# A gated cross-attention block: maxima in 14 units per chunk, and query and key projections from two float32r halves

**Profile.** The page is one execution under the profiler, slowest core; times in us unless marked ns, Lnnn a source line. Parts: engine busy times, 40 slices in busy tenths (PEclk is TensorE's granted clock), DMA queues, the critical chain, the costliest instruction groups (busy, mean ns, idle before and its releaser), DMA issues.

```text
span 1436.0 us, 20122 instructions
## 1 busy us (share of the span) xinstructions
PE 1297.6 (90%) x7026; PEld 686.4 (48%) x7026; DVE 963.1 (67%) x1278; ACT 596.7 (42%) x717; POOL 930.9 (65%) x407
## 2 busy tenths in 40 slices
PE   5899999999999999999999999999998789599238
PEld 3444444444445445444444545454544334277127
DVE  6766667666766566666666676666767885658982
ACT  3244444444444344444444344444343334247730
POOL 0177787778787777788778777887787787301100
PEclk8999999999999999999999999999999999799669
DMA  4000000000000000000000000000001000000001
GB/s 119 8 4 1 1 12 5 1 1 11 6 2 1 3 15 1 1 1 16 1 1 1 17 1 1 1 16 1 1 1 48 1 1 1 22 0 1 0 0 59
DMA packets 24434, 13.86 MB, mean 10 GB/s; under 512 B 13962, under 2 KB 24076, under 8 KB 24332
## 3 DMA queue, kind: packets, MB, share of 16 engines
q1 hardware_dynamic: 24332, 12.53, 3.2%
HBM read 10.29 MB, written 2.10 MB: 9 GB/s over the span
## 4 chain that ended last, share of the span: by engine, by line
PE 63%; DVE 29%; issue 3%; ACT 2%; POOL 1%; DMA 0%; DVEq 0%; SPq 0%; POOLq 0%
PE scores L970 19%; PE desk L970 17%; PE ob L970 15%; DVE mx L665 11%; PE mb L970 11%; DVE desk L717 8%; DVE lanes L844 1%; POOL psum_p L448 1%; DVE o_sb L720 1%; DVE xacc L701 1%; DVE gate L942 1%; ACT up L624 1%; PE scores L987 1%; DVE gate L915 1%; DVE st L645 1%
## 5 line engine op out<-in xcount | busy, mean ns | idle before, releaser
L448 POOL TENSOR_TENSOR psum_p<-psum_p,ring 128x1024 f32<-128x1024 f32 (+1 forms) x352 | 837.1, 2378 | 168.4 <-ACT ring L545 131.7
L665 DVE TENSOR_REDUCE mx<-mb 128x2 f32<-128x800 f32 x499 | 495.6, 993 | 295.6 <-PE mb L970 295.5
L545 ACT ACTIVATE ring<-scores 128x1024 f32<-128x1024 f32 (+1 forms) x416 | 403.8, 1022 | 398.8 <-PE scores L970 398.8
L970 PE MATMUL ob<-ring,v_pair 128*64 128x512 f32 (+1 forms) x1664 | 405.8, 607 | 0.2 <-ACT o_sb L556 0.2
L970 PE MATMUL mb<-k_hi,q_hi 64*128 64x400 f32 x998 | 214.2, 425 | 39.8 <-DVE mx L665 25.5
L970 PEld LDWEIGHTS mb<-k_hi,q_hi 64*128 64x128 f32 x998 | 93.8, 184 | 265.5 <-DVE mx L665 159.6
L970 PEld LDWEIGHTS ob<-ring,v_pair 128*64 128x64 f32 (+1 forms) x1664 | 103.3, 136 | 193.5 <-issue 141.7
L444 POOL TENSOR_TENSOR psum_p<-ring 128x1024 f32<-128x1024 f32 x32 | 75.5, 2360 | 149.2 <-ACT ring L545 136.6
L970 PE MATMUL scores<-q_hi,d_hi 64*128 64x512 f32 (+1 forms) x832 | 167.0, 397 | 0.0
L970 PE MATMUL scores<-q_hi,d_lo 64*128 64x512 f32 (+1 forms) x832 | 166.1, 394 | 0.0
L970 PE MATMUL scores<-q_lo,d_hi 64*128 64x512 f32 (+1 forms) x832 | 166.1, 394 | 0.0
(11 more groups left out here) (166 smaller groups left out, 1049.7 us busy)
## 6 DMA issues: line engine op xcount, KB each, us to landing
xacc<-in_x SPq DMA_DIRECT2D x4, 512.0 KB, 6.5
out<-xacc SPq DMA_DIRECT2D x4, 512.0 KB, 2.9
v_pair<-in_ctx SPq DMA_DIRECT2D x2, 768.0 KB
w_k<-in_L_xattn_Wk SPq DMA_DIRECT2D x16, 64.0 KB, 2.1
w_q<-in_L_xattn_Wq SPq DMA_DIRECT2D x16, 64.0 KB, 2.0
w_v<-in_L_xattn_Wv SPq DMA_DIRECT2D x16, 64.0 KB, 2.1
w_o<-in_L_xattn_Wo SPq DMA_DIRECT2D x8, 128.0 KB, 2.1
shift<-nmT SPq DMA_DIRECT2D x64, 2.0 KB
```

Source lines behind the costliest of these rows:

```text
L448: nc.gpsimd.tensor_tensor(acc, acc, ring[0:rows, i % RING, :], ALU.add).then_inc(added, 1)
L545: nc.scalar.activation(ring[0:rows, i % RING, :], sc[i % 2][0:rows, :], ACT.Exp, scale=SCALE)\
L665: nc.vector.tensor_reduce(mx[:, :, j, u], bank[:, :, 0:MPIECES[u][1]], AX.X, ALU.max)\
L970: return nc.tensor.matmul(out_, lhsT, rhs, start=start, stop=stop, skip_group_check=onto)
```

**Timings so far.**

| what | value |
| --- | --- |
| time, median of three runs (lowest to highest) | 1440.66 us (1435.27 to 1442.89) |
| the profiled execution's own time, and its span | 1437.77 us, 1436.0 us |
| busy share of the span: TensorE, VectorE, ScalarE, GpSimd | 90%, 67%, 42%, 65% |
| TensorE's granted clock over the span | 0.962 |
| chain that ended last, by engine | TensorE 63%, VectorE 29%, issue 3%, ScalarE 2% |
| of the chain: the maximum units on TensorE, and their reductions on VectorE | 11%, 11% |
| TensorE busy between 332 and 464 us | 130.05 of 132.00 us |

**Computes.**

```python
# attention
Q = einsum('bsm,hmd->bhsd', layernorm(x), Wq)
K = einsum('bsm,hmd->bhsd', ctx, Wk)
V = einsum('bsm,hmd->bhsd', ctx, Wv)
A = softmax(einsum('bhsd,bhtd->bhst', Q, K) / sqrt(64), axis=-1)
x = x + tanh(g_xattn[0]) * (concat_heads(A @ V) @ Wo)
# feed-forward part: layernorm, activations rounded to 16 bits, weights to 4 bits
x = x + tanh(g_ffn[0]) * ffn(layernorm(x), w_gate, w_up, w_down)
```

**Patch.** The maxima of a token tile go over the 1602 key columns in other pieces: before, four of 400, 400, 402 and 402 for each tile, 16 units per chunk; after, two of 512, one of 404, and one of 174 that is done for two tiles in one unit, 14 units per chunk. The order of the units is in a table, and the number of units per double step of a pass is new. Query and key projections no longer multiply f32 by f32: weights, normalised input and context are each split in a float32r half and a float32r remainder, and three products of halves are added up, six matmuls for a piece. The first pair's keys stay plain. ScalarE makes the weights' upper halves and GpSimd the lower ones, for each pair; GpSimd splits the context once, ScalarE and VectorE the input once.

```diff
-HALF = 400
-MPIECES = [(0, HALF), (HALF, HALF), (2 * HALF, HALF + 2), (TE - HALF - 2, HALF + 2)]
-UNITS = (TOK // CHUNKS) * len(MPIECES)
+WIDE, MIDDLE = 512, 404
+REST = TE - 2 * WIDE - MIDDLE
+MORDER = [["m0", "w00", "m1", "w01", "r0", "w10", "m2", "w11", "m3", "w20", "r2", "w21", "w30", "w31"],
+          ["m0", "w00", "m1", "w01", "w10", "r0", "w11", "m2", "w20", "m3", "w21", "w30", "r2", "w31"]]
+UNITS = len(MORDER[0])
...
-WITHIN_M = {2: "Q1", 6: "V0", 10: "V1", 14: "V2"}
+WITHIN_M = {2: "Q1", 5: "V0", 8: "V1", 11: "V2"}
...
+HIGH_AT, LOW_AT = {"K": 2, "Q": 8}, {"K": 5, "Q": 18}
...
-TWO_UNITS = [3, 2, 2, 4, 3, 2, 2, 2, 2, 3, 3, 2, 2]
+TWO_UNITS = [2, 2, 2, 2, 2, 2, 2, 2, 3, 3, 2, 2, 2]
...
+def max_unit(c, n):
+    name = MORDER[(c + 1) % 2][n]
+    j = int(name[1])
+    if name[0] == "r":
+        return [j, j + 1], 3, 2 * WIDE + MIDDLE, REST
+    if name[0] == "m":
+        return [j], 2, 2 * WIDE, MIDDLE
+    return [j], int(name[2]), WIDE * int(name[2]), WIDE
...
 # GpSimd
+            def weights_low(k, q):
+                n, high, low = (0, wq_high, wq_low) if k == "Q" else (1, wk_high, wk_low)
+                pool.wait_ge(high, q + (1 if k == "Q" else 0))
+                nc.gpsimd.tensor_tensor(w_lo_qk[n][:, :, :], w_qkv[n][:, :, :], w_hi_qk[n][:, :, :].bitcast(F32),
+                                        ALU.subtract).then_inc(low, 1)
...
+            pool.wait_ge(zeroed, 4)
+            weights_low("Q", 0)
+            pool.wait_ge(took_act, 4)
+            pool.wait_ge(took_dve, 4)
+            for kt in range(KT):
+                nc.gpsimd.tensor_copy(ctx_hi[:, kt, :], ctxT[:, kt, :]).then_inc(ctx_high, 1)
+            for kt in range(KT):
+                pool.wait_ge(ctx_high, kt + 1)
+                nc.gpsimd.tensor_tensor(ctx_lo[:, kt, :], ctxT[:, kt, :], ctx_hi[:, kt, :].bitcast(F32),
+                                        ALU.subtract).then_inc(ctx_split, 1)
...
 # VectorE, unit_max
+                tiles, u, _, w = max_unit(c, n)
...
-                nc.vector.tensor_reduce(mx[:, :, j, u], bank[:, :, 0:MPIECES[u][1]], AX.X, ALU.max)\
-                  .then_inc(max_free, 1)
+                maxima = mx[:, :, tiles[0]:tiles[-1] + 1, u]
+                scored = bank[:, :, 0:len(tiles) * w].rearrange("p h (j n) -> p h j n", n=w)
+                if len(tiles) == 1:
+                    maxima, scored = mx[:, :, tiles[0], u], bank[:, :, 0:w]
+                nc.vector.tensor_reduce(maxima, scored, AX.X, ALU.max).then_inc(max_free, 1)
...
 # TensorE, desk_piece
-                    src, w = (xnT, w_qkv[0]) if k == "Q" else (ctxT, w_qkv[1])
+                    m, hi, lo = (0, xn_hi, xn_lo) if k == "Q" else (1, ctx_hi, ctx_lo)
                     c0, cols = (n * CHUNK, CHUNK) if k == "Q" else k_cols(n)
-                    for kt in range(KT):
-                        last = mm(bank[:, 0:cols], w[:, kt, :], src[:, kt, c0:c0 + cols], kt == 0, kt == KT - 1)
+                    terms = [(w, x_, kt) for kt in range(KT)
+                             for w, x_ in ((w_hi_qk[m], hi), (w_lo_qk[m], hi), (w_hi_qk[m], lo))]
+                    for i, (w, x_, kt) in enumerate(terms):
+                        last = mm(bank[:, 0:cols], w[:, kt, :], x_[:, kt, c0:c0 + cols], i == 0, i == len(terms) - 1)
...
 # TensorE, unit_scores
-                for h in range(2):
-                    own = slice(h * D, (h + 1) * D)
-                    last = mm(bank[:, h, 0:w], q_hi[b][own, j * P:(j + 1) * P], k_hi[b][own, k0:k0 + w])
+                for m, j in enumerate(tiles):
+                    for h in range(2):
+                        own, tok = slice(h * D, (h + 1) * D), (4 * c + j) * P
+                        last = mm(bank[:, h, m * w:(m + 1) * w], q_hi[b][own, tok:tok + P], k_hi[b][own, k0:k0 + w])
```

More of the change, by code:

```diff
@@ L46 @@
 N_TURNED = 24
-ACT_TURNED = [0, 2, 4, 6, 8]
-DVE_TURNED = [n for n in range(N_TURNED) if n not in ACT_TURNED]
 N_WT = 8
@@ L183, in gated_block @@
         pair_buffers(0)
-        xnT = sb("xnT", [P, KT, S])
+        xn_hi = sb("xn_hi", [P, KT, S], F32R)
+        xn_lo = sb("xn_lo", [P, KT, S], F32R)
         ctxT = sb("ctxT", [P, KT, TE])
+        ctx_hi = sb("ctx_hi", [P, KT, TE], F32R)
+        ctx_lo = sb("ctx_lo", [P, KT, TE], F32R)
         pair_buffers(1)
@@ L193, in gated_block @@
         w_qkv = [sb(f"w_{n}", [P, KT, P]) for n in "qkv"]
+        w_hi_qk = [sb(f"w{n}_hi", [P, KT, P], F32R) for n in "qk"]
+        w_lo_qk = [sb(f"w{n}_lo", [P, KT, P], F32R) for n in "qk"]
         w_o = sb("w_o", [P, M])
-        mx = sb("mx", [P, 2, TOK // CHUNKS, len(MPIECES)])
+        mx = sb("mx", [P, 2, TOK // CHUNKS, 4])
         nm = sb("nm", [P, 2 * TOK // CHUNKS])
@@ L257, in gated_block @@
         turned = sem("turned")
+        ctx_high, ctx_split = sem("ctx_high"), sem("ctx_split")
+        wq_high, wk_high, wq_low, wk_low = sem("wq_high"), sem("wk_high"), sem("wq_low"), sem("wk_low")
         took_act, took_dve = sem("took_act"), sem("took_dve")
@@ L310, in turned_to @@
             kt, c = (n // 4, n % 4) if n < 8 else (n % 2, n % 8 // 2)
-            dst = ctxT if n < 8 else xnT if n < 16 else xq_hi
+            dst = ctxT if n < 8 else xn_hi if n < 16 else xq_hi
             if n < 8 and c == 3:
@@ L448, in add, with window @@
                     nc.gpsimd.tensor_tensor(acc, acc, ring[0:rows, i % RING, :], ALU.add).then_inc(added, 1)
-            def window(p):
+            def weights_low(k, q):
[3 more added lines that the diff above has]
+                                        ALU.subtract).then_inc(low, 1)
+            def window(p, last=False):
                 for i in range(STEPS):
+                    for k in "KQ":
+                        if i == LOW_AT[k] and not last:
+                            weights_low(k, p + 1)
                     add(p, i)
+            pool.wait_ge(zeroed, 4)
[8 more added lines that the diff above has]
+                                        ALU.subtract).then_inc(ctx_split, 1)
             window(0)
@@ L457, in _ @@
                 window(2 + 2 * n)
-            window(PAIRS - 1)
+            window(PAIRS - 1, last=True)
             for c in range(1, CHUNKS, 2):
@@ L520, in desk_piece, with weights_high @@
                     nc.scalar.activation(nmT[:, :], bank[0:2 * TOK // CHUNKS, 0:P], ACT.Copy).then_inc(desk_free, 1)
+            def weights_high(k, q):
+                n, arrived, high = (0, wq_in, wq_high) if k == "Q" else (1, wk_in, wk_high)
+                act.wait_ge(arrived, q * 32 + 32)
+                nc.scalar.activation(w_hi_qk[n][:, :, :], w_qkv[n][:, :, :], ACT.Copy).then_inc(high, 1)
             act.wait_ge(consts, 1)
@@ L527, in _ @@
             for name in PROLOGUE:
+                if name == "K1":
+                    weights_high("Q", 0)
                 if name == "K2":
@@ L534, in _ @@
                 if name == "Q0":
-                    take_turned(8, *turned_to(8))
+                    for n in (8, 9):
+                        take_turned(n, *turned_to(n))
                 desk_piece(-1, name, 0)
+                if name == "Q0":
+                    for n in range(10, 16):
+                        take_turned(n, *turned_to(n))
             def exp(p, i):
@@ L567, in window @@
                         desk_piece(p, order[2 * d], 1 - b)
+                    for k in "KQ":
+                        if d == HIGH_AT[k] and not last:
+                            weights_high(k, p + 1)
                     if (2 * d + 1) % TT == 0:
@@ L656, in take_turned, with unit_max @@
                 last.then_inc(took_dve, 1)
-            def unit_max(g, n, deep):
-                bank = mpair[(g * UNITS + n) % 3] if deep else mpair[0]
-                j, u = n // 4, n % 4
+            def unit_max(p, c, n, deep):
+                g = p * CHUNKS + c
+                bank = mpair[(c * UNITS + n) % 3] if deep else mpair[0]
+                tiles, u, _, w = max_unit(c, n)
                 if n == 0 and not (isinstance(g, int) and g == 0):
@@ L759, in second_layernorm, with lower_half @@
                 nc.vector.tensor_reduce(lo_x[:, tiles], xacc[:, tiles, :], AX.X, ALU.min).then_inc(x_range, 1)
+            def lower_half(n):
+                kt, c = n % 2, n % 8 // 2
+                cols = slice(c * CHUNK, (c + 1) * CHUNK)
+                dve.wait_ge(took_act, n - 3)
+                nc.vector.tensor_tensor(xn_lo[:, kt, cols], quad[n % 4], xn_hi[:, kt, cols].bitcast(F32),
+                                        ALU.subtract).then_inc(took_dve, 1)
             for n in range(1, 8, 2):
@@ L772, in _ @@
                 if j == 7:
-                    take_turned(9, *turned_to(9))
+                    lower_half(8)
+                    lower_half(9)
             for name in ("K2", "K3"):
                 desk_piece(-1, name, 0)
-            for n in range(10, 14):
-                take_turned(n, *turned_to(n))
+            for n in range(10, 12):
+                lower_half(n)
             desk_piece(-1, "Q0", 0)
```

(52 more changed lines are left out.)

**Forecast.** TensorE was taken to bound the eight passes. Savings of 3.5 + 1.6 + 1 = 6.1 us in each of seven passes and 2.6 us in the last, about 45 us, gave 1395 us, range 1370 to 1422.

**After the run.** Slower: a run takes 1.3% more time than it did.

The kernel with the change takes 1459.11 us (1457.23 to 1460.24), beside 1440.38 us for the kernel before in the same comparison: a ratio of 1.0133, 95% interval 1.0104 to 1.0163. It is 1.3% slower, a small change but clear of the noise.

What follows compares the result with a forecast made beforehand.

Steps and rivals of the forecast that it cites:

- TensorE bounds the passes, in a chain with VectorE's reductions: Eight passes over the head pairs: TensorE bounds them, waits alternating with VectorE maxima through one bank; 146.1 us a pass.
- Shorter projections, 3.5 us a pass: Query and key projections in each of seven passes: full pieces fall from 1.95 to 1.4 us, saving 3.5 us a pass.
- Eight units less, 1.6 us a pass, and less waiting, 1 us: Maximum units, eight of 64 fewer a pass: saves 1.6 us of TensorE time and 1 us waiting for the bank.
- The way to slower, wide reductions at 7.7 us a pass: TensorE waits out 0.24 us more at 32 wide units a pass: 7.7 us, about 1453 us; slower overall had chance 0.07.
- GpSimd's work stays off the path, and the prologue evens out: GpSimd's two weight subtractions a pass add nothing; in the prologue its context split is offset by shorter query pieces.
- The last pass 2.6 us shorter: Last pass, which prepares nothing for a next one: only the units and waiting terms save there, 2.6 us.

**Why the prediction was wrong.**

The prediction was 1395 us, 45 us faster; the change made the kernel 1.3% slower (1459.11 us).

**The step that failed** is the one on the units and the wait: eight units less a pass were to save 1.6 us of TensorE's time and 1 us of its waiting for VectorE's reductions. In the changed kernel TensorE waited more, 29.4 us for the reductions in seven passes where it had waited 4.5.

**The main cause of the outcome** was the place of one maximum unit (scores of a token tile against a piece of the keys, which VectorE reduces to their maximum), which the prediction did not look at. A pass goes through the key blocks two at a time, in double steps, 13 for each pair of chunks, and the new table puts three units into the ninth. There TensorE has no projection or other desk piece to do between the second unit and the third; both use one bank, and VectorE makes a reciprocal and a product for the softmax sums before it reduces the second. TensorE idles 1.66 us, twice a pass, and in 11 of these 14 cases the granted clock then stands at half, so that eight value matmuls take, in one of them, 3.50 us in place of 1.94. With that one unit moved to the eleventh double step, where an output projection stands between, the kernel took 1429.71 us, 0.9957 of the time before, and a pass 143.66 us in place of 148.06. With the move the time lost to the granted clock (length times one minus the clock, summed over short slices) fell by 2.91 us a pass (3.42 less 0.51) and TensorE's idle time by 2.52 (39.8 us in seven passes, then 22.1). The two make more than 4.40, so part of the gain was lost again elsewhere in the pass; the runs don't show where. And the kernel before, with one of its units put into the ninth double step and nothing else changed, took 1460.58 us, 1.7% longer (a single run). How much the place costs depends on the rest: with the f32 projections kept, the new pieces and table together cost 1.77 us a pass, beside 4.43 with the new projections; the clock stood at half behind 2 of the 14 stalls only.

Point by point:

- *TensorE bounds the passes, in a chain with VectorE's reductions.* Right, but the step from it was wrong: fewer units were taken to mean less waiting. What counts is what TensorE has to do while the bank is read. The number per double step stood in the diff; the kernel's lists of desk pieces have none at that double step.
- *Shorter projections, 3.5 us a pass.* Right in kind, too large. (By the prediction's own 1.95 and 1.4 us a piece, seven make 3.9 and not the 3.7 from which it took 0.2.) A piece took 1.92 us before, near the estimate, but 1.59 after, not 1.4: of its six streams the first and the last hold TensorE 0.33 and 0.32 us. Seven times 0.33 is 2.3 us; with the projections alone a pass took 2.47 us less and the kernel 1427.15 us, 0.9930 of before.
- *Eight units less, 1.6 us a pass, and less waiting, 1 us.* This term failed, also without the stall: with the one unit moved, a pass with 56 units took 143.66 us, one with 64 units and the same projections 143.63. VectorE's busy time did fall, by 1.5 us a pass, and TensorE's by 0.5, but TensorE's idle time rose by 0.5. The reductions' time is what costs: when they read 400 columns at most, a pass fell to 140.09 us with TensorE's work unchanged. That run took work off VectorE as a whole and also made the single reduction shorter. The fewer units had taken work off VectorE without a gain, which speaks for the length of the single reduction but doesn't prove it.
- *The way to slower, wide reductions at 7.7 us a pass.* The reduction of 1024 elements was sized well, 1.225 us measured. It names a real cost, of which a run that also eased VectorE gave back 3.57 us, but not the one that decided: the stall comes with the old widths too. That the 1453 us forecast for this way lie near the measured time is chance.
- *GpSimd's work stays off the path, and the prologue evens out.* In the passes no stall shows from it; the prologue lost 3.7 us. Some of this may be scatter: in the run of the kernel before with one unit moved, whose prologue is unchanged, the first pass's copy of the last values came at 65.3 us and not at 63.0. But GpSimd's split of the context did hold up VectorE's layer norm. One of the 16 normalising instructions took 3.641 us where none took over 0.412 before:

```profile
L836 DVE TENSOR_SCALAR ring<-xacc,mv,rs x16: 398/404/3641, 22.5 to 33.4; 128x256 f32<-128x256 f32 x16
```

```profile
L770 DVE TENSOR_SCALAR ring<-xacc,mv,rs x16: 404/406/412, 22.4 to 28.7; 128x256 f32<-128x256 f32 x16
```

- *The last pass 2.6 us shorter.* From the last pass's copy of the last values, near its start, to the end the kernel took 4.0 us more; with the projections alone it was 3.7 more, with the units alone 7.0. The trace shows where: up to its last value matmuls the last pass took 147.6 us in place of 143.2, and the granted clock cost 10.3 us there in place of 3.4, by the same sum over slices. In the kernel before with one unit moved, where it cost 3.4 us again, this end took the same 350.3 us. What made the clock fall more often there wasn't tried.

In sum a pass changed by -2.47 us (projections), +0.03 (units) and +4.40 (the unit's place), which is the 1.96 us measured: seven passes make 13.7 of the 21.4 us by which the span grew, the prologue 3.7 and the end 4.0. Between that and the 45 us that were to be saved lie some 66 us: about 31 are the unit's place, 18 the gain from fewer units that did not come, 7 the projections, 7 the last pass and 4 the prologue. So even with the one unit moved the kernel, at 1429.71 us, stays 35 us above the forecast.

**What to carry to other kernels.**

Where two engines hand one buffer to and fro, look at what the waiting engine has to do between two uses: one more use at a step without filler work cost this kernel more than all its savings. Count the time that one handover holds the buffer, and not only the number of handovers: the same columns in fewer, longer units gained nothing. And try a change of two parts one part at a time; here the projections alone made the kernel faster, the units alone slower.

**What the runs showed of the hardware.**

The same idle time of TensorE did not cost the same. In the changed kernel 11 of the 14 stalls of 1.66 us were followed by a stretch of some 3.3 us at 1.2 GHz; with the f32 projections and the same table it was 2 of 14, and the value matmuls behind the others kept their 1.94 us. In the kernel before, with one unit moved into that double step, it was 2 of 14 too. Both have the f32 projections, but what decides it no run here shows. The Trainium skill's page "TensorE: Matmul & The Clock Gate", section "What's actually happening", says that a gate passes half or all of the clock's pulses by how busy TensorE has lately been; the trace agrees on the two levels (1.00 and 0.50).

VectorE's instruction of 3.641 us stood beside GpSimd's subtraction on the context, which ran from 19.91 to 27.05 us:

```profile
19.91 7.14 POOL L491 TENSOR_TENSOR ctx_lo<-ctxT,ctx_hi 128x1602 fp32r<-128x1602 f32 x2
...
22.50 6.64 DVE L836 TENSOR_SCALAR ring<-xacc,mv,rs 128x256 f32<-128x256 f32 x8
```

These eight took 6.64 us, and the next eight, after GpSimd had ended, 2.66 us. The long one ran from 23.56 to 27.20 us, beside the second of GpSimd's two instructions (23.45 to 27.06 us). The Trainium skill's page "SBUF — State Buffer", section "Who interferes with whom", says that some VectorE instructions, `tensor_scalar` among them, can use a pair of ports that GpSimd shares, and that whoever comes second is then blocked until the first has finished; the trace agrees, with 3.641 us for one that takes 0.406 alone.
